# Mean squares of the attention heads: four accumulating squares against one square and a sum

## The edit

The four squares of a chunk, each with an accumulated sum of its own, become one square over all 512 elements on ScalarE, written to `sq`, and a sum over each 128 elements on VectorE. On VectorE the sums of chunks 0 and 1 come ahead of `scale(m, 0)`, and that of chunk 2 between `scale(m, 0)` and `scale(m, 1)`.

```diff
+        sq_done = sig("sq2_done", 3)
...
                 def mean_square(n, c):
 
                     q_ready.wait(act, n, c + 1)
-                    rq_done.wait(act, n.before(), c + 1)
-                    for h in range(4):
-                        i = act.activation(sq[:, c, h], pj[c][:, h * P:(h + 1) * P], ACT.Square, scale=P ** -0.5,
-                                           accum_out=ms[:, c, h:h + 1])
-                    i.then_inc(ms_done.sem, 1)
+                    ms_done.wait(act, n.before(), c + 1)
+                    act.activation(sq[:, c].rearrange("p h d -> p (h d)"), pj[c][:], ACT.Square,
+                                   scale=P ** -0.5).then_inc(sq_done.sem, 1)
...
+                def mean_square(n, c):
+                    sq_done.wait(v, n, c + 1)
+                    rq_done.wait(v, n.before(), c + 1)
+                    v.tensor_reduce(ms[:, c], sq[:, c], AX.X, ALU.add).then_inc(ms_done.sem, 1)
+
...
                 def ahead(n):
+                    for c in range(3):
+                        mean_square(n, c)
                     for c in range(3):
                         scale(n, c)
...
                     if m is not None:
+                        mean_square(m, 0)
+                        mean_square(m, 1)
                         scale(m, 0)
+                        mean_square(m, 2)
                         scale(m, 1)
```

## What the kernel has to compute

```python
def _ln(x, w, b):
    mu = jnp.mean(x, axis=-1, keepdims=True)
    var = jnp.mean(jnp.square(x - mu), axis=-1, keepdims=True)
    return (x - mu) * jax.lax.rsqrt(var + EPS) * w + b
...
q = _ln(_fp8_linear_pertensor(ln_out, wq, wq_scale, q_in_scale).reshape(b, s, g, hpg, d), qln_w, qln_b)
k = _ln(_fp8_linear_pertensor(ln_out, wk, wk_scale, k_in_scale).reshape(b, s, g, d), kln_w, kln_b)
core = _gqa(q, k, v).reshape(b, s, nh * d)
```

## The kernel as it stood

| what | value |
|---|---|
| median of 3 executions | 987.52 us (982.48 to 989.51) |
| the profiled execution: time, span | 985.96 us, 984.1 us |
| busy over the span: TensorE, VectorE, ScalarE, GpSimd | 801.5, 670.7, 489.6, 367.5 us |
| one ScalarE pass over 512 elements out of PSUM (line 831) | 682 ns, mean |
| row maxima of the second stage (line 1832), 32 of them | start between 425.9 and 782.6 us |

### Profiler output for the unedited kernel

One profiled execution on the slowest core, in us unless ns is written; L12 is line 12 of the kernel. 1 busy time (PEld: TensorE's weight loads), 2 busy tenths in 40 slices (PEclk: granted clock), 3 DMA queues, 4 the chain that ended last, 5 costly groups with the idle time before them and its releaser, 6 DMA issues. The chain is left out here.

```text
span 984.1 us, 16728 instructions
## 1 busy us (share of the span) xinstructions
PE 801.5 (81%) x5768; PEld 577.9 (59%) x5768; DVE 670.7 (68%) x1268; ACT 489.6 (50%) x1407; POOL 367.5 (37%) x447
## 2 busy tenths in 40 slices
PE   4797778997885954488898888889898847999997
PEld 2264445777784953145566566656565634777775
DVE  5887996794395348559887777777777758444443
ACT  4598654552312332467765656565657425322221
POOL 2945543443243254546644443454344303000000
PEclk9899997897555557579899999999999956999998
DMA  5111013104303121201500000000000300000000
GB/s 181 31 41 41 9 17 84 19 11 123 118 22 86 43 86 43 86 25 51 202 1 1 2 0 0 0 0 0 0 0 1 111 11 1 7 6 7 10 6 12
DMA packets 59259, 36.80 MB, mean 37 GB/s; under 512 B 41184, under 2 KB 50240, under 8 KB 59200
## 3 DMA queue, kind: packets, MB, share of 16 engines
q1 hardware_dynamic: 59200, 36.03, 12.9%
HBM read 30.99 MB, written 5.03 MB: 37 GB/s over the span
## 5 line engine op out<-in xcount | busy, mean ns | idle before, releaser
L1733 POOL TENSOR_TENSOR rq<-rq,mhalf 128x4 f32<-128x4 f32 x96 | 97.1, 1011 | 7.5
L1017 POOL TENSOR_TENSOR acc<-acc,far 128x488 f32<-128x488 f32 x54 | 57.8, 1072 | 97.4 <-DVE acc L1165 97.3
L1165 DVE SCALAR_TENSOR_TENSOR acc<-ring,cw,acc 128x504 f32<-128x504 f32 x108 | 79.1, 734 | 19.5 <-ACT far L832 18.1
L1732 POOL TENSOR_TENSOR rq<-ms,epsw 128x4 f32<-128x4 f32 x96 | 19.7, 205 | 170.1 <-ACT sq L1649 169.8
L608 PE MATMUL ring<-region 128*128 128x512 f16 (+1 forms) x156 | 56.2, 370 | 27.5 <-DVE acc L1165 19.3
L1564 PE MATMUL scb<-kT,qT 128*128 128x64 f32 x512 | 65.9, 283 | 14.3 <-ACT kT L1663 14.3
L1564 PEld LDWEIGHTS scb<-kT,qT 128*128 128x128 f32 x512 | 61.4, 196 | 22.2 <-ACT kT L1663 22.2
L238 POOL TENSOR_TENSOR region<-region,wmean 128x1024 f32<-128x1024 f32 x12 | 30.9, 2574 | 92.2 <-DVE wmean L231 92.1
L1649 ACT ACTIVATE sq<-pjA 128x128 f32<-128x128 f32 x128 | 33.6, 278 | 62.5 <-PE pjA L1538 62.5
L831 ACT ACTIVATE acc<-ring,cw 128x512 f32<-128x512 f32 x54 | 36.8, 682 | 48.8 <-PE ring L610 47.6
L1820 DVE TENSOR_TENSOR qn<-pjA,rq 128x512 f32<-128x512 f32 x32 | 22.1, 691 | 51.6 <-POOL rq L1733 51.4
(11 more groups left out here) (319 smaller groups left out, 2451.8 us busy)
## 6 DMA issues: line engine op xcount, KB each, us to landing
region<-in_w SPq DMA_DIRECT2D x16, 512.0 KB, 3.7
region<-in_wu SPq DMA_DIRECT2D x6, 704.0 KB, 6.3
region<-in_wproj SPq DMA_DIRECT2D x8, 512.0 KB, 5.7
Uoff<-in_w SPq DMA_DIRECT2D x6, 640.0 KB, 5.4
region<-in_wd SPq DMA_DIRECT2D x4, 512.0 KB, 7.4
ud_dram<-region SPq DMA_DIRECT2D x48, 32.0 KB, 1.7
Ue<-ud_dram SPq DMA_DIRECT2D x3, 512.0 KB, 3.2
yd_dram<-Yn SPq DMA_DIRECT2D x3, 512.0 KB, 2.7
```

Of the source, the lines that this page charges most:

```text
L1017: pool.tensor_tensor(a[:, :, 3:], a[:, :, 3:], f[:, :, 0:T - 3], ALU.add).then_inc(summed, 1)
L1165: i = v.scalar_tensor_tensor(dst, src, cw[:, c, 3 - tap:4 - tap], dst, ALU.mult, ALU.add)
L1733: pool.tensor_tensor(rq[:, c], rq[:, c], mhalf[:], ALU.pow).then_inc(rq_done.sem, 1)
```

## Measured

Change in run time: +2.1%.

The kernel takes 1010.39 us with the change (four executions, 998.29 to 1014.25) against 985.33 us before: a ratio of 1.021, 95% interval 1.0107 to 1.0313. It is slower, by an amount between 1.1% and 3.1%. The forecast was 1000 us, between 988 and 1014.

A forecast was written before the change was run, and what follows sets the result against it. VectorE was to set the second stage's period: 273.4 us busy + 65.3 sums + 22.4 waiting + some 10 other waits gave 371 us against 359.2, about 12 more. Forecast for the kernel: 1000 us, between 988 and 1014.

The forecast's parts named there:

- no engine was full: Second stage before the change: TensorE busy 88%, VectorE 76%, ScalarE 64%; the loop is held by handing chunks between engines.
- ScalarE had room: Second stage: replacing four 0.28 us squares per chunk by one 0.68 us pass helps only by starting the chain earlier.
- VectorE would set the period: Plain second-stage unit: with the three sums added, VectorE takes about 10.95 us against 10.44 and sets the period.
- GpSimd's 1.4 us: Steady unit: GpSimd's 0.21 + 1.01 us after the first sum, with handovers, before the first scaling can start.
- left 0.7 us idle: Steady unit: VectorE's wait ahead of the first scaling that the second sum, covering 0.7 us, does not fill.
- The period was to be 10.95 us: Plain unit on VectorE: 10.44 - 2.21 of old waits + 2.04 of sums + 0.7 idle.
- Units that project a finished tile: Second-stage units that project a tile: held by TensorE, so they lose less than plain units; no size given.
- the sum over the whole stage: Second stage: 273.4 us busy + 65.3 sums + 22.4 waiting + some 10 other waits, 371 us against 359.2.
- the term for VectorE's other waits: Second stage: VectorE's waits for scores and at the ends, some 10 us.
- not 65: Second stage: VectorE busy time added by the sums, 32 units x 2.04 us = 65.3 us.
- the forecast's 22.4: Second stage: VectorE's remaining waiting for GpSimd, 32 units x 0.7 us.
- lose more: First units of the second stage, where VectorE also quantises: they lose more than plain units; no size given.

## Afterwards

### Why the prediction was right in its direction and where it missed

**The main cause, as the runs show it.** The squares and sums belong to the second stage, which has 32 units; VectorE starts one row maximum in each. About three quarters of the stage's loss lie in its first units (15.7 of 20.7 us, up to the tenth row maximum): with the old squares back in units 0 to 7 alone the kernel took 990.39 us, ratio 1.0062, and with the change in those units alone 998.65 us, ratio 1.0171. The kernel before took 987 us beside them. The largest piece, 11.0 us, lies in five units in which VectorE also quantises inputs and had little idle time: 56.85 us busy of 61.06 us. There the change does two things. It puts three sums of 0.68 us into each unit: over the five units VectorE's busy time rises by 9.2 us. And it makes GpSimd's two steps, 0.20 and 1.01 us, start only when VectorE has reached the sums in its own queue, while before they ran under VectorE's other work: VectorE's waits for GpSimd rise from 2.1 to 4.0 us. Together a unit takes 2.20 us longer. Each part was taken away or done alone over these five units:

| kernel | five quantising units, us | VectorE busy, us | its waits for GpSimd, us |
|---|---|---|---|
| before | 61.06 | 56.85 | 2.1 |
| before, with three more sums per unit whose results nobody reads | 67.42 | 65.41 | none |
| the change | 72.04 | 66.04 | 4.0 |
| the change, sums over 8 elements | 69.50 | 58.68 | 8.9 |
| the change, two sums moved ahead of the softmax | 67.84 | 65.44 | none |
| the change, sums over 8 elements and two of them moved ahead of the softmax | 62.93 | 58.62 | 2.2 |

In every row some 2 us are left beside busy time and waits for GpSimd, so these two account for the differences. Neither part alone explains the loss, and neither alone removes it: shorter sums turn mostly into longer waits for GpSimd (1.30 + 0.47 us in one unit). TensorE's clock is no rival in these units: with the change in the first eight units alone, four of them in a row took 14.29 to 14.31 us at granted clocks between 0.76 and 1.00. Of the 5.3 us that the next three units lose this is not shown; there the granted clock was 0.87 against 1.00.

**Right: the time hangs on VectorE, and what ScalarE saves does not shorten it.** The forecast had said that no engine was full, that ScalarE had room and that VectorE would set the period. ScalarE was 47 us less busy after the change and the kernel was slower.

**Right: how a steady unit is laid out.** The forecast let the second sum cover part of GpSimd's 1.4 us, left 0.7 us idle and let the third sum cover the next wait. The trace has 13.5 us of waits for GpSimd over 21 steady units, 0.64 us each, all ahead of the first scaling and none ahead of the second. The period was to be 10.95 us; plain units take 10.7 to 11.0.

**Mis-sized: what a steady unit loses.** The forecast took 10.44 us as the period before and so a loss of 0.5 us per unit. 10.44 was the shortest of three kinds of plain period (10.44, 10.72, 10.78), and it became 10.72 to 10.74 in most tiles. The sums overlap their neighbours, so that three add 1.8 us of busy time (38.0 us over 21 units) and not 2.04. The loss over the 21 steady units is 4.97 us, 0.24 us each. Units that project a finished tile lose nothing, 13.12 and 13.13 us, as the forecast had it in words, but for the first of the 21, which took 14.28 us at a granted clock of 0.95.

**The step that failed: the sum over the whole stage, and in it the term for VectorE's other waits.** The forecast came to 12 us more; measured from the first square to row maximum 31, the stage takes 20.7 us more (377.0 against 356.3). The sums add 57 us of busy time and not 65, mostly because of the overlap, and the waits for GpSimd are 20.3 us, close to the forecast's 22.4. But VectorE's idle time outside those waits, put at some 10 us, was 19 us already before (356.3 - 271.3 busy - 66.2 waiting for GpSimd) and is 29 us after (377.0 - 328.1 - 20.3). The term left out gaps too short for the list of waits, some 7 us both times, and the sums' own waits for ScalarE's square, 8.1 us, for which the forecast had no place. The two errors, 8 us too many for the sums and 19 too few for the idle time, partly cancel; that the total came out as near as it did is in that part luck. The forecast's one remark on the first units, that they "lose more", was true and had no number: a separate sum for them would have had the 2 us per unit that VectorE, without idle time, cannot hide. Only the wait on top of it could not be seen from the steady unit alone.

**Not in the forecast.** In the profiled executions the second stage began 7.3 us later after the change, behind code that is the same; the granted clock of that code was 0.74 against 0.76. In the profiles of the six other kernels of the experiments, five of which hold the change or a part of it, the stage began at 414.4 to 418.5 us, against 415.6 before and 422.9 after. Whether the change has any part in that was not tested; the interval of the ratio, 1.0107 to 1.0313, holds the stage's 20.7 us (2.1%) without it.

### What to carry to other kernels

Before work is moved to an engine, look at the busy share of that engine in each kind of unit and not over the stage: VectorE's 76% was 93% in the units that also quantise inputs and 74% in the steady loop, and the first lost nine times as much per unit. Moving one step of a chain into the queue of the engine that also consumes the chain's result puts everything between the two into that engine's order: with the sums right ahead of the scaling VectorE waited 0.81 us per unit for GpSimd, with the softmax between them not at all. A cheaper instruction on an engine that has room brought nothing here, since the work it handed on landed on a fuller engine of the same chain.

### What the runs showed of the hardware

A sum on VectorE over 4 x 128 elements per partition took 676 ns and one over 4 x 8 took 177 ns. Worked out from these two, that is about 1.04 ns per element and 144 ns that do not depend on the size. The Trainium skill, "VectorE: DVE Perf Modes", section "The TRN2 errata", says that instructions which read from SBUF pay a fixed extra latency on VectorE and ScalarE and advises larger tiles; the two sums agree that there is a fixed part, with 16 times the elements in less than 4 times the time. A square of 512 elements from PSUM took 597 ns on ScalarE. Four accumulating squares of 128, in the first chunk each 277 ns with a reading of 211 ns, came every 0.25 us, so that the fused form costs about 1.0 us per chunk, well under the sum of its durations.

The same VectorE operation on 1024 elements per partition (a mask in the quantising) took 0.72 us while GpSimd multiplied inputs (four operations, 2.69 us) and 0.43 us in the same unit when GpSimd was idle, with the change and without it. The Trainium skill, "GPSIMD Engine Reference", section "Specifications", says that GpSimd shares SBUF interfaces with VectorE and that some forms of VectorE's instructions contend for them; the rows agree, but no run took GpSimd's work away to isolate it.
